# A two-layer graph kernel: picks found one tile ahead, a graph's rows reloaded in quarters

### Which function is being tuned?

```python
h = relu(layernorm(x))
scores = where(adj != 0, -arange(2048), -inf)
vals, idx = top_k(scores, 25)                    # the first 25 neighbours
agg = h[idx], -inf where there is none, max over the 25
agg = where(degree <= 25, max(agg, 0), agg)
x = x + relu(concat([h, agg]) @ W0 + b0)

h = relu(layernorm(x))
wh = h @ W1
e = leaky_relu((wh @ a[:256])[:, None] + (wh @ a[256:])[None, :], 0.2)
e = where(adj > 0, e, -9e15)
x = x + softmax(e) @ wh
```

### What was edited?

The stages that find a tile's picks get a letter of their own, "v", and run for tile k+1 in step k; "p", which only names the picks of tile k out of the keys, stands ahead of the maxima. The signs and transposes ("b") run for tile k+2. Tile 0's picks are found whole in step 0. The 25th key is copied out, since the keys are overwritten before TensorE reads it. The reload of `gather_h` becomes four transfers of 0.5 MB with a semaphore each, the first in the phase letter "l", the others in the next step, "L".

```diff
-    (20, 32, "nbpgusoamr", "nbpgusoamr"),
+    (20, 32, "nbvpgusoamr", "nbvpgusoamr"),
 ...
+        last_key = sb("last_key", [P, 2])
 ...
@@ SyncE
             sp.dma_start(adj_pick[:], tile_rows(adj_rows, 0)).then_inc(adj_pick_loaded, 16)
+            sp.wait_ge(nbr_made, 1)
+            sp.dma_start(adj_pick[:], tile_rows(adj_rows, 1)).then_inc(adj_pick_loaded, 16)
 ...
                 if "b" in stages:
-                    sp.wait_ge(nbr_made, k + 1)
-                    sp.dma_start(adj_pick[:], tile_rows(adj_rows, k + 1)).then_inc(adj_pick_loaded, 16)
+                    sp.wait_ge(nbr_made, k + 2)
+                    sp.dma_start(adj_pick[:], tile_rows(adj_rows, k + 2)).then_inc(adj_pick_loaded, 16)
+                if "L" in stages:
+                    graph = k // TILES_PER_GRAPH
+                    load_quarter(1, graph)
+                    if not at(k, ATTEND_LAG):
+                        hold(sp, z_made, k - ATTEND_LAG)
+                    load_quarter(2, graph)
+                    if not at(k, ATTEND_LAG):
+                        hold(sp, pt_ps_made, (k - MULTIPLY_LAG) * CHUNKS)
+                    load_quarter(3, graph)
 ...
                 elif "l" in stages:
-                    load_graph(k)
+                    graph_stored(k // TILES_PER_GRAPH)
+                    hold(sp, row_ps_made, k - 1)
+                    load_quarter(0, k // TILES_PER_GRAPH)
 ...
+            def load_quarter(q, graph):
 ...
+                tiles = slice(4 * q, 4 * q + 4)
+                sp.dma_start(gather_h[:, tiles, :], table_rows.rearrange("(t p) c -> p t c", p=P)[:, tiles, :]
+                             ).then_inc(gather_h_loaded[q], 16)
@@ VectorE
+                def name_picks():
+
+                    dve.tensor_copy(last_key[:, slot:slot + 1], top_keys[:, GATHERED:PICKS])
                     dve.tensor_scalar(picks[:, slot, :], top_keys[:, 0:PICKS], -1.0,
                                       table_base[:, bass.ds(k // TILES_PER_GRAPH, 1)], ALU.mult,
                                       ALU.add).then_inc(picks_made, 1)
 ...
+                if "v" in stages:
+
+                    grouped = bytes_to_values(k + 1)
 ...
                 if "u" in stages:
                     dve.wait_ge(rows_loaded[slot], in_slot(upd, slot) * (GATHERED * 16))
                     wait(dve, ha_ps_made, upd)
                     wait(dve, rest_made, upd)
+                if "p" in stages and not at(k, 0):
+                    name_picks()
+                if "u" in stages:
                     if at(k, UPDATE_LAG):
                         after(done(dve.memset(update_ps[:], 0.0)))
                     maximum(range(0, 8))
@@ ScalarE
                     first_tiles()
+                    make_sign(1)
+                    square_half(1, 0)
+                    square_half(1, 1)
 ...
                 if "b" in stages:
-                    make_sign(k + 1)
+                    make_sign(k + 2)
@@ TensorE
-                    pe.transpose(pick_ps, top_keys[:, GATHERED:PICKS].broadcast_to([P, P]), ident[:]).then_inc(pick_ps_made, 1)
+                    pe.transpose(pick_ps, last_key[:, 1 - slot:2 - slot].broadcast_to([P, P]), ident[:]).then_inc(pick_ps_made, 1)
 ...
-                    pe.wait_ge(gather_h_loaded, ((k - 1) // TILES_PER_GRAPH + 1) * 16)
                     for node_tile in range(TILES_PER_GRAPH):
+                        if node_tile % 4 == 0:
+                            pe.wait_ge(gather_h_loaded[node_tile // 4], ((k - 1) // TILES_PER_GRAPH + 1) * 16)
```

More of the change, by code:

```diff
@@ L67 @@
 PHASES = [
[L68 to L72, removed]
-    (20, 32, "nbpgusoamr", "nbpgusoamr"),
-    (32, 34, "nbpgusoamr", "nbpgusoamrl"),
+    (0, 2, "nbvpf", "nbvpfgl"),
+    (2, 4, "nbvpfguh", "nbvpfguhs"),
+    (4, 16, "nbvpfguhs", "nbvpfguhs"),
+    (16, 18, "nbvpguhs", "nbvpguhsol"),
+    (18, 20, "nbvpgusocaL", "nbvpgusoam"),
+    (20, 32, "nbvpgusoamr", "nbvpgusoamr"),
+    (32, 34, "nbvpgusoamr", "nbvpgusoamrl"),
 ]
@@ L78 @@
 GRAPH_PHASES = [
-    (0, 2, "nbpgusocamr", "nbpgusoamr"),
-    (2, 14, "nbpgusoamr", "nbpgusoamr"),
-    (14, 16, "nbpgusoamr", "nbpgusoamrl"),
+    (0, 2, "nbvpgusocamrL", "nbvpgusoamr"),
+    (2, 14, "nbvpgusoamr", "nbvpgusoamr"),
+    (14, 16, "nbvpgusoamr", "nbvpgusoamrl"),
 ]
 LAST_PHASES = [
[L85 to L91, removed]
+    (98, 100, "nbvpgusocamrL", "nbvpgusoamr"),
+    (100, 110, "nbvpgusoamr", "nbvpgusoamr"),
+    (110, 112, "bvpgusoamr", "bvpgusoamr"),
+    (112, 114, "bvpgusoamr", "bvpgusoamrl"),
+    (114, 116, "bvpgusocamrL", "bvpgusoamr"),
+    (116, 126, "bvpgusoamr", "bvpgusoamr"),
+    (126, 128, "vpgusoamr", "pgusoamr"),
     (128, 130, "gusoamr", "usoamre"),
@@ L283, in graph_layers @@
         vals_made, picks_made = sem("vals_made"), sem("picks_made")
-        gather_h_loaded, pick_ps_made = sem("gather_h_loaded"), sem("pick_ps_made")
+        gather_h_loaded, pick_ps_made = [sem(f"gather_h_loaded{i}") for i in range(4)], sem("pick_ps_made")
         one_hot_made, row_ps_made, row_copied = sem("one_hot_made"), sem("row_ps_made"), sem("row_copied")
@@ L336, in step @@
                 if at(k, 1):
-                    load_graph(k)
+                    graph_stored(0)
+                    for q in range(4):
+                        load_quarter(q, 0)
                 if "b" in stages:
-                    sp.wait_ge(nbr_made, k + 1)
-                    sp.dma_start(adj_pick[:], tile_rows(adj_rows, k + 1)).then_inc(adj_pick_loaded, 16)
+                    sp.wait_ge(nbr_made, k + 2)
[9 more added lines that the diff above has]
+                    load_quarter(3, graph)
                 if "o" in stages:
@@ L364, in step, with graph_stored @@
                 elif "l" in stages:
-                    load_graph(k)
-            def load_graph(k):
-                graph = k // TILES_PER_GRAPH
+                    graph_stored(k // TILES_PER_GRAPH)
+                    hold(sp, row_ps_made, k - 1)
+                    load_quarter(0, k // TILES_PER_GRAPH)
+            def graph_stored(graph):
                 for stored in h_stored:
                     hold(sp, stored, (graph + 1) * (TILES_PER_GRAPH // 2 * 16))
-                if at(k, 1):
+            def load_quarter(q, graph):
+                if at(graph, 0):
                     table_rows = first_table[0:NODES, :]
                 else:
-                    hold(sp, row_ps_made, k - 1)
                     table_rows = table[bass.ds(graph % TABLE_GRAPHS * TABLE_ROWS, NODES), :]
-                sp.dma_start(gather_h[:], table_rows.rearrange("(t p) c -> p t c", p=P)).then_inc(gather_h_loaded, 16)
+                tiles = slice(4 * q, 4 * q + 4)
+                sp.dma_start(gather_h[:, tiles, :], table_rows.rearrange("(t p) c -> p t c", p=P)[:, tiles, :]
+                             ).then_inc(gather_h_loaded[q], 16)
             run_steps(sp, step)
@@ L556, in group_round, with key_part, bytes_to_values @@
                     return done(dve.match_replace(then, eight, now, 0.0))
+                def key_part(part):
+                    wide = [P, TOP, GROUP]
+                    if part == 0:
+                        return done(dve.tensor_copy(top_int[:], top_val[:]))
+                    if part == 1:
+                        return done(dve.tensor_scalar(top_col[:], top_int[:], 8, 3, ALU.logical_shift_right,
+                                                      ALU.logical_shift_left))
+                    if part == 2:
+                        return done(dve.tensor_tensor(nbr_bits[:], top_int[:].unsqueeze(2).broadcast_to(wide),
+                                                      group_bits[:], ALU.bitwise_and))
+                    if part == 3:
+                        return done(dve.tensor_tensor(col_keys[:], top_col[:].unsqueeze(2).broadcast_to(wide),
+                                                      group_off[:], ALU.subtract))
+                    if part == 4:
+                        return done(dve.scalar_tensor_tensor(
+                            keys[:, 0, :], nbr_bits[:].rearrange("p t o -> p (t o)"), 0,
+                            col_keys[:].rearrange("p t o -> p (t o)"), ALU.not_equal, ALU.mult))
+                    if part < KEY_PARTS - 1:
+                        n = (part - 5) // 2
+                        eight, now, then = top_keys[:, 8 * n:8 * n + 8], keys[:, n % 2, :], keys[:, 1 - n % 2, :]
+                        if part % 2 == 1:
+                            return done(dve.max(eight, now))
+                        return done(dve.match_replace(then, eight, now, 0.0))
+                def name_picks():
+                    dve.tensor_copy(last_key[:, slot:slot + 1], top_keys[:, GATHERED:PICKS])
+                    dve.tensor_scalar(picks[:, slot, :], top_keys[:, 0:PICKS], -1.0,
+                                      table_base[:, bass.ds(k // TILES_PER_GRAPH, 1)], ALU.mult,
+                                      ALU.add).then_inc(picks_made, 1)
+                def bytes_to_values(tile):
```

(40 more changed lines are left out.)

### What did one profiled run look like?

How to read it: one execution, slowest core, us unless ns; L and a number is a source line. 1 busy time by engine, 2 the same in 40 slices (tenths; PEclk the granted TensorE clock), 3 DMA queues, 4 the chain that set the end, 5 groups by cost and what they waited for, 6 DMA issues and landing times. The chain is left out here.

```text
span 4127.0 us, 66939 instructions
## 1 busy us (share of the span) xinstructions
PE 3324.9 (81%) x18436; PEld 2609.3 (63%) x18436; DVE 3295.8 (80%) x10072; ACT 1914.6 (46%) x2544; POOL 2924.8 (71%) x3105
## 2 busy tenths in 40 slices
PE   3565678888888888888888888888888888888889
PEld 2453456666666666666666666666666666666667
DVE  6777778888888878887888878888788888887855
ACT  3222245454545445544545454454454554545356
POOL 5777777777777777777777777777777777777700
PEclk9677679999999999999999999999999999999989
DMA  7555566668666776667666676666766666666533
GB/s 250 167 155 170 163 209 204 208 205 217 214 195 208 205 207 215 198 208 204 211 211 203 208 191 220 209 205 198 218 203 208 204 191 217 198 199 195 156 117 109
DMA packets 330988, 812.47 MB, mean 197 GB/s; under 512 B 67555, under 2 KB 199398, under 8 KB 297830
## 3 DMA queue, kind: packets, MB, share of 16 engines
q0 software_dynamic: 147456, 402.85, 35.3%
q1 hardware_dynamic: 130694, 359.98, 24.7%
q10 hardware_dynamic: 52704, 48.00, 3.5%
HBM read 756.02 MB, written 54.53 MB: 196 GB/s over the span
## 5 line engine op out<-in xcount | busy, mean ns | idle before, releaser
L430 POOL DMA_INDIRECT rows<-table,picks x2688 | 2552.2, 949 | 857.7 <-issue 803.6
L992 PE MATMUL pt_ps<-gather_h,one_hot 128*128 128x256 f32 x4096 | 961.9, 395 | 46.1 <-DVE one_hot L546 46.0
L918 PE MATMUL att_ps<-wh,prob_t 128*128 128x257 f32 (+1 forms) x4096 | 982.1, 383 | 4.5 <-ACT prob_t L806 3.7
L532 DVE TENSOR_TENSOR update_ps<-update_ps,rows 128x256 f32<-128x256 f32 x2816 | 968.3, 429 | 0.0
L992 PEld LDWEIGHTS pt_ps<-gather_h,one_hot 128*128 128x128 f32 x4096 | 799.1, 198 | 207.5 <-issue 62.2
L918 PEld LDWEIGHTS att_ps<-wh,prob_t 128*128 128x128 f32 x4096 | 750.0, 193 | 99.2 <-ACT prob_t L806 7.9
L430 POOL DMA_INDIRECT rows<-first_table,picks x384 | 364.5, 949 | 145.7 <-issue 135.6
L883 PE MATMUL nbr_ps<-ident_b,nbr_sign 128*128 128x128 bf16 x2048 | 177.0, 236 | 355.6 <-ACT nbr_sign L757 330.7
L529 DVE SCALAR_TENSOR_TENSOR update_ps<-update_ps,rows 128x256 f32<-128x256 f32 x256 | 97.8, 428 | 390.0 <-DMA rows<-table,picks 349.0
L843 ACT ACTIVATE h<-x,ln_shift,ln_scale 128x256 f32<-128x256 f32 x128 | 76.8, 600 | 695.0 <-DVE ln_shift L691 695.0
L883 PEld LDWEIGHTS nbr_ps<-ident_b,nbr_sign 128*128 128x128 bf16 x2048 | 138.4, 105 | 404.5 <-issue 221.8
(11 more groups left out here) (105 smaller groups left out, 4299.5 us busy)
## 6 DMA issues: line engine op xcount, KB each, us to landing
adj_pick<-adj SPq DMA_DIRECT2D x128, 1024.0 KB
adj_att<-adj SPq DMA_DIRECT2D x128, 1024.0 KB, 5.3
rows<-table,picks POOLq DMA_INDIRECT x2688
x_upd<-x SPq DMA_DIRECT2D x128, 128.0 KB
x_rows<-x ACTq DMA_DIRECT2D x128, 128.0 KB
x_att<-x_rows SPq DMA_DIRECT2D x128, 128.0 KB
out<-result ACTq DMA_DIRECT2D x128, 128.0 KB
gather_h<-table SPq DMA_DIRECT2D x7, 2048.0 KB
```

Source lines behind the costliest of these rows:

```text
L430: pool.indirect_dma_start(out=rows[:, slot, i * CH:(i + 1) * CH], out_offset=None, in_=first_table if "f" in stages else table, in_offset= ...
L532: written[i % 2] = done(dve.tensor_tensor(half, half, place, ALU.max))
L918: last = pe.matmul(att_ps[:, 0:CH + 1], prob_t[:, q, j, :], wh[:, bass.ds(place, 1), :], start=node_tile == 0, stop=node_tile == TILES_PER ...
L992: last = pe.matmul(row_ps, one_hot[:, node_tile, :], gather_h[:, node_tile, :], start=node_tile == 0, stop=node_tile == TILES_PER_GRAPH - 1)
```

### What were the times without the change?

| | before |
|---|---|
| median of 3 runs (lowest, highest) | 4125.5 us (4120.91, 4126.01) |
| the profiled execution's own time | 4128.77 us |
| its span in the trace | 4127.0 us |
| TensorE busy | 3324.9 us, 81% |
| VectorE busy | 3295.8 us, 80% |
| GpSimd busy | 2924.8 us, 71% |
| ScalarE busy | 1914.6 us, 46% |
| HBM traffic over the span | 196 GB/s |
| granted TensorE clock, mean | 0.921 |

### What did the forecast say?

The prediction took GpSimd's gathers to set the pace: 45 us of waits for picks gone less 9 us lost at the head made 36 us less, so 4,089 us, with a range of 4,076 to 4,109 us.

### Faster or slower?

Change in run time: -0.76%.

The changed kernel took 4090.4 us (4089.4 to 4091.3, four runs) against 4123.2 us (4116.3 to 4126.0, four runs) for the kernel before: a ratio of 0.9924, with a 95% interval of 0.9912 to 0.9936. The medians are 33 us apart; the two profiled executions, with spans of 4127.0 and 4087.3 us, are 39.7 us apart. The one of before took 4128.8 us, 5.6 us over its median and more than any of the four timed runs.

What follows compares the result with a forecast made beforehand.

Steps and rivals of the forecast that it cites:

- the head: Stretch before GpSimd's first gather: first graph's stores begin 10 to 11 us later, first gather at about 41 us, 9 us lost.
- GpSimd as the pace: Where the change acts, GpSimd sets the pace: 3,072 gathers of 0.95 us with 0.30 us between, 3,840 us.
- Picks ready some 20 us ahead: From naming after tile k-2's rows land: picks ready some 20 us before GpSimd asks; longest wait before was 6.7 us.
- nearly all of 45 us gone: GpSimd's waits for picks, 63.0 us in 59 places, 45 us beyond ordinary gaps: nearly all was to go.
- VectorE's extra copy: On VectorE: one small copy more per tile, which was not to matter because VectorE isn't the bound.
- The four transfers change little: On GpSimd's path: the reload's four transfers were to change little; no size given.
- The fear that their waits on SyncE hold other loads back by more than 45 us: At graphs' starts: reload's waits delay other loads by over 45 us; with 10 us late stores, about 4,140 us.
- The sum, 36 us less and 4,089 us: Whole kernel: 45 us of waits gone minus 9 us at the head, 36 us less, 4,089 us.

### Why the prediction held

The main cause, as the runs show it: GpSimd's unbroken gathers set the end of this kernel, and naming a tile's picks ahead of VectorE's maxima took away GpSimd's waits for them, 63.0 us in 59 places before (45 us beyond the ordinary 0.30 us gap) and none after. With the naming alone put back to the end of VectorE's step, the kernel took 4129.8 us instead of 4090.4 us. The prize was larger than the 33 us between the medians: about 10 us of it went into a later start of the gathers (the head), and with that undone the kernel took 4079.7 us. The profiled spans of the kernels, split at GpSimd's first and last gather:

| kernel | first gather, us | run of gathers, us | behind it, us | span, us | median, us |
|---|---|---|---|---|---|
| before | 31.9 | 3898.4 | 196.8 | 4127.0 | 4123.2 (4124.3 beside the next and the last three) |
| before, with the four transfers alone | 31.6 | 3885.4 | 197.1 | 4114.1 | 4120.5 |
| changed | 41.7 | 3849.7 | 195.9 | 4087.3 | 4090.4 |
| changed, one transfer for the reload | 41.8 | 3850.2 | 194.6 | 4086.5 | 4087.9 |
| changed, first rows stored ahead of the sign | 30.7 | 3851.5 | 195.4 | 4077.6 | 4079.7 |
| changed, picks named at the step's end | 42.1 | 3885.5 | 196.7 | 4124.3 | 4129.8 |

Point by point:

- GpSimd as the pace, 3,072 gathers of 1.25 us, 3,840 us in all: it held. Wherever the picks are named early, the run is 3,850 to 3,852 us long; a gather and its gap take 1.253 us in the mean, which is where the 10 us over 3,840 come from. The Trainium skill, page "Perfetto Trace Analysis", section "Identifying the Most-Contended Engine", looks for the limit at the engine with the highest occupancy, and doesn't go by the matmul busy share for TensorE; by that it would be VectorE here (80%). The measurement differs: GpSimd, at 71%, sets the end, as its gaps of 0.30 us don't count as busy.
- Picks ready some 20 us ahead, and nearly all of 45 us gone: it held. At the tile that had the longest wait before, the second tile aside, they are 22 us ahead, and no tile from the third on has less than 19.7 us. The run of gathers became 48.7 us shorter. Of this, 46 us are idle time of GpSimd (939.2 + 63.0 + 1.2 - 21.7 = 981.7 us between its gathers before, 934.0 + 1.5 = 935.5 us after); 2.5 us are that the gathers themselves took less time in sum (2914.2 us instead of 2916.7 us).
- VectorE's extra copy isn't felt: it is 0.153 us a tile, 19.6 us in all, and VectorE's waits for gathered rows fell from 387.5 to 303.1 us, so the copy and the shorter span came out of its idle time.
- The four transfers change little: taken out of the changed kernel they left 4087.9 us, and put alone into the kernel before they gave a ratio of 0.9994 (0.9984 to 1.0004). The trace with the four transfers alone has some 11 us less of waits, but it is of the shortest of ten executions (4116.1 us) and that of the kernel before of a longer one than usual (4128.8 us), so no effect of the transfers is shown. The fear that their waits on SyncE hold other loads back by more than 45 us didn't come true: GpSimd never stood at a graph's start.
- The head, 9 us lost because SyncE waits for ScalarE's sign of the second tile before it stores the first graph's rows: the first gather came 9.8 us later, and with the stores put ahead of that wait the time fell by 10.7 us. The mechanism was the one forecast, the size 1 to 2 us short. The stores began 11.5 us later and not 10 to 11, as four other transfers stand between the sign and them in SyncE's order. That the first gather moves by less than the stores had no reason given. The trace shows one: in the kernel before, the first gather had waited for tile 0's picks (30.8 us) and not for the stores (there by 29.9 us). In the change these picks are ready 1.1 us earlier, so putting the stores ahead brought the first gather 11.0 us forward, and not 9.8 us.
- The sum, 36 us less and 4,089 us: 33 us less between the medians, 4090.4 us. Between the two traces it is 39.7 us: 48.7 less in the run, 9.8 more in the head, 0.9 less behind it. The two traced executions aren't typical: that of before took 4128.8 us, 5.6 us over its median, and that of the change 1.0 us under its own, which makes up the gap between 33 and 39.7 us. So the 45 us were read from an execution longer than usual. That the usual one holds a few us less of waits isn't shown by a trace, but the times point there: the kernels that name the picks late spread over 10 to 19 us (4 to 19 runs each), those that name them early over 2 to 3 us (4 runs each).

Two or three us can't be told apart here between runs that weren't made side by side. Whether one reload transfer is really faster than four with the picks named early (4087.9 against 4090.4 us) stays open.

### What carries over to other kernels?

An engine at 71% busy can set the end: count its gaps, see which are fixed (0.30 us behind each gather here) and which are waits, and take only the excess of the waits as the prize. When a slow issuer waits for a few indices that another engine computes, do that computing a tile ahead and name the result at the first point where its buffer is free, not at the end of a long step. Then look at what the moved work drags to the front of the program: one wait put into SyncE's order ahead of 16 stores cost 10 us of a 45 us gain, and moving that wait behind them gave it back.

### What did the runs show of the hardware?

The pace of GpSimd's indirect gathers was steady: 0.95 us and a gap of 0.30 us in nearly every case, at the graphs' starts with a 2 MB reload beside them too, so that three kernels with different heads and reloads have runs of gathers within 2 us of each other in 3,850 us. The landing is what varies. Where VectorE waited for a tile's rows, they came 3.1 us after the tile's last gather in the median of the kernel before, but up to 10.9 us after it at the last tiles of a graph. At one such tile it was 10.9 us in the kernel before and 7.9 us (1485.7 to 1493.6 us) in the changed one. With the reload in one transfer again and all else as in the change it was 9.6 us, so a single tile doesn't tell the two reloads apart.
